# One group's normalised tokens transposed through DRAM and VectorE instead of TensorE

**Profiler page.** How to read it: one execution, slowest core, us unless ns; L and a number is a source line. 1 busy time by engine, 2 the same in 40 slices (tenths; PEclk the granted TensorE clock), 3 DMA queues, 4 the chain that set the end, 5 groups by cost and what they waited for, 6 DMA issues and landing times.

```text
span 97.9 us, 3181 instructions
## 1 busy us (share of the span) xinstructions
PE 91.8 (94%) x762; PEld 87.8 (90%) x762; DVE 69.7 (71%) x281; ACT 65.0 (66%) x192; POOL 60.3 (62%) x109
## 2 busy tenths in 40 slices
PE   5999999999999999999999999999999999999910
PEld 5996757999989999999999999999999999999900
DVE  2252495976560999798859947898589985978871
ACT  0735776784778889757984788489837567757600
POOL 4007976359999199839972979189408929405260
PEclk9999999999999999999999999999999999999999
DMA  1999999999998996787477979936464531030322
GB/s 41 281 308 315 207 306 388 320 309 375 384 412 307 371 305 140 203 254 126 113 211 142 245 194 371 371 123 184 135 192 114 159 123 46 0 107 0 109 59 57
DMA packets 24645, 20.56 MB, mean 210 GB/s; under 512 B 7986, under 2 KB 19506, under 8 KB 24498
## 3 DMA queue, kind: packets, MB, share of 16 engines
q1 hardware_dynamic: 24192, 20.08, 67.6%
q10 hardware_dynamic: 434, 0.27, 1.2%
HBM read 18.24 MB, written 2.10 MB: 208 GB/s over the span
## 4 chain that ended last, share of the span: by engine, by line
PE 87%; DVE 5%; issue 3%; POOLq 1%; POOL 1%; DVEq 0%
PE p_hid L476 27%; PE p_out L499 26%; PE p_last L449 7%; PE p_lo L412 6%; PE p_last L508 4%; PE p_t L465 3%; PE p_lo L439 3%; PE p_lo L440 2%; PE p_hi L420 2%; DVE tok L805 1%; PE p_hi L426 1%; PE p_t L392 1%; PE p_out L412 1%; PE p_out L420 1%; DVE stats L889 1%
## 5 line engine op out<-in xcount | busy, mean ns | idle before, releaser
L649 ACT ACTIVATE hidT<-p_hid,b_hid 128x128 f32<-128x128 f32 x128 | 36.6, 372 | 12.7 <-PE p_hid L476 11.8
L476 PE MATMUL p_hid<-x1T,w_hid 128*128 128x128 f32 x256 | 33.9, 275 | 0.0
L476 PEld LDWEIGHTS p_hid<-x1T,w_hid 128*128 128x128 f32 x256 | 31.1, 192 | 0.1
L499 PE MATMUL p_out<-wo_sb,hidT 128*128 x200 | 26.6, 276 | 0.1
L499 PEld LDWEIGHTS p_out<-wo_sb,hidT 128*128 128x128 f32 x200 | 24.3, 192 | 0.5 <-issue 0.5
L301 POOL TENSOR_TENSOR tok<-tok,b_last 128x128 f32<-128x128 f32 x32 | 13.6, 460 | 6.3 <-DMA b_last<-in_rows_dram 6.3
L306 POOL TENSOR_TENSOR rstd<-mv,minus_half 128x4 f32<-128x4 f32 x7 | 7.1, 1015 | 14.6 <-DVE mv L775 14.6
L330 POOL TENSOR_TENSOR rstd<-mv,minus_half 128x2 f32<-128x2 f32 x14 | 11.2, 801 | 7.0 <-DVE mv L801 6.9
L323 POOL TENSOR_TENSOR tok<-tok,bo_row 128x128 f32<-128x128 f32 x32 | 14.0, 467 | 1.2 <-DVE bo_row L846 1.2
L784 DVE TENSOR_SCALAR n_tok<-tok,mv,rstd 128x128 f32<-128x128 f32 x28 | 10.2, 426 | 1.4 <-POOL rstd L306 1.4
L315 POOL TENSOR_TENSOR tok<-n_tok,gb_row 128x512 f32<-128x512 f32 x8 | 10.2, 1270 | 0.9 <-DVE n_tok L759 0.8
(11 more groups left out here) (97 smaller groups left out, 113.2 us busy)
## 6 DMA issues: line engine op xcount, KB each, us to landing
w_hid<-in_wi_dram SPq DMA_DIRECT2D x32, 256.0 KB, 5.2
wo_sb<-in_wo_dram SPq DMA_DIRECT2D x1, 2048.0 KB, 9.6
tok<-in_x_dram SPq DMA_DIRECT2D x7, 256.0 KB, 5.0
out_dram<-tok SPq DMA_DIRECT2D x7, 256.0 KB, 3.1
w_first<-in_w_dram SPq DMA_DIRECT2D x20, 64.0 KB, 3.8
wo_early<-in_wo_dram SPq DMA_DIRECT2D x4, 256.0 KB, 7.3
x_blocks<-in_x_dram SPq DMA_DIRECT2D x12, 64.0 KB, 2.6
bo_row<-in_rows_dram SPq DMA_DIRECT2D x1, 512.0 KB, 7.7
```

The source lines that it names most:

```text
L476: mm = nc.tensor.matmul(p_hid[i % 2][:, k, :], w_hid[:, i % SLOTS, k * P:(k + 1) * P], x1T[:, i, :], start=True, stop=True)
L499: mm = nc.tensor.matmul(out_at, hidT[:, i % 2, k, :], second, start=(k == 0 and i < N - 1), stop=(k == KI - 1))
L649: nc.scalar.activation(hidT[:, i % 2, k, :], p_hid[i % 2][:, k, :], ACT.Gelu, bias=b_hid[:, bass.ds(e, 1), k]).then_inc(hidT_ready, 1)
```

**Timings so far.**

- time, median of 3 runs: 100.15 us (99.61 to 100.22)
- time of the profiled execution: 99.67 us
- its span: 97.9 us
- TensorE matmul busy: 91.8 us (94%)
- VectorE busy: 69.7 us (71%)
- ScalarE busy: 65.0 us (66%)
- GpSimd busy: 60.3 us (62%)
- DMA, stretch 50 to 60 us: 84% busy, 208 GB/s
- DMA, stretch 60 to 70 us: 69% busy, 225 GB/s
- the chain that ended last: PE 87%, DVE 5%, issue 3%

**Reference program.**

```python
def _L0_cond_ref(x, condition, ...):
    out_nr = _gelu(x @ w1_nr + b1_nr) @ w2_nr + b2_nr
    out_tsr = _gelu(x @ w1_tsr + b1_tsr) @ w2_tsr + b2_tsr
    h = _gelu(x @ w1_sr + b1_sr)          # 128 -> 256
    h = _gelu(h @ w2_sr + b2_sr)
    out_sr = h @ w3_sr + b3_sr
    y = x + where(c == 0, out_nr, where(c == 1, out_tsr, where(c == 2, out_sr, 0)))
    return (y - mean(y)) * rsqrt(var(y) + 1e-5) * gamma + beta

def _L1_cond_ref(x1, expert_idx, Wi, bi, Wo, bo, gamma, beta):
    h = _gelu(x1 @ Wi[expert] + bi[expert])
    r = h @ Wo[expert] + bo[expert] + x1
    return (r - mean(r)) * rsqrt(var(r) + 1e-12) * gamma[expert] + beta[expert]
```

**Change tried.** The normalised tokens of group 5 are stored to a DRAM scratch, gathered back as 32 x 32 blocks, and block-transposed by VectorE into `nT`, which ScalarE reads in place of `p_t`. The loads of input weights 20 to 23 are issued two before and two after the store to scratch, and the result stores come in another order among the loads.

```diff
+    BOUNCED = (5,)
+        n_dram = nc.dram_tensor("n_dram", [len(BOUNCED) * G, S, H], F32).ap()
+        n_blocks = sb("n_blocks", [P, len(BOUNCED), G, S])
+        nT = sb("nT", [P, G, S])
...
+            def bounce_out(n):
+                sp.wait_ge(n_ready, n * G + G)
+                sp.dma_start(n_dram[(n - 5) * G:(n - 4) * G].rearrange("n s h -> s n h"), n_tok[:, n % 2]).then_inc(n_bounced[n], 16)
+
+            def bounce_in(n):
+                sp.wait_ge(n_bounced[n], 16)
+                for b in range(P // B):
+                    cols = slice(b * B, b * B + B)
+                    sp.dma_start(n_blocks[cols, n - 5].rearrange("t n (m h) -> t (n m) h", h=B),
+                                 n_dram[(n - 5) * G:(n - 4) * G, :, cols].rearrange("n (m t) h -> t (n m) h", t=B)
+                                 ).then_inc(n_blocks_loaded[n], 16)
...
-            for g in range(1, NG):
-                if 2 <= g < NG - 2:
-                    load_w_hid((g + 2) * G, G)
-                if g < NG - 1:
-                    store((g - 1) * G, G)
+            load_w_hid(4 * G, G)
+            load_w_hid(5 * G, 2)
+            bounce_out(5)
+            load_w_hid(5 * G + 2, 2)
+            bounce_in(5)
+            store(0, G)
+            load_w_hid(6 * G, G)
+            store(G, G)
+            load_w_hid(7 * G, G)
+            store(2 * G, G)
+            for g in range(3, NG - 2):
+                store(g * G, G)
             store((NG - 2) * G, G)
...
-                    pe.wait_ge(x1T_copied, 2 * n - 2)
-                    transpose_n(n - 1)
+                    if n - 1 not in BOUNCED:
+                        pe.wait_ge(x1T_copied, 2 * n - 2)
+                        transpose_n(n - 1)
                     hidden(i + G)
...
             def copy_x1T(n):
-                act.wait_ge(x1T_done, 2 * n + 2)
-                nc.scalar.activation(group(x1T, n), p_t[:], ACT.Identity, bias=cols0[:, BETA:BETA + 1],
+                if n in BOUNCED:
+                    act.wait_ge(nT_turned, n - 5 + 1)
+                else:
+                    act.wait_ge(x1T_done, 2 * n + 2 if n < 5 else 2 * n)
+                nc.scalar.activation(group(x1T, n), nT[:] if n in BOUNCED else p_t[:], ACT.Identity, bias=cols0[:, BETA:BETA + 1],
                                      scale=cols0[:, GAMMA:GAMMA + 1]).then_inc(x1T_copied, 2)
...
                     gelu_hidden(i + 1, ex[1])
                     gelu_hidden(i + 2, ex[2])
+                    if n - 2 in BOUNCED:
+                        copy_x1T(n - 2)
                     gelu_fin(n)
                     gelu_hidden(i + 3, ex[3])
-                    copy_x1T(n - 1)
+                    if n - 1 not in BOUNCED:
+                        copy_x1T(n - 1)
...
+            def turn_n(n):
+                if n - 1 in BOUNCED:
+                    dve.wait_ge(x1T_copied, 2 * n)
+                dve.wait_ge(n_blocks_loaded[n], 16 * (P // B))
+                nc.vector.transpose(flat(nT), flat(n_blocks[:, n - 5])).then_inc(nT_turned, 1)
+
             def norm0(n):
                 par = n % 2
                 if n >= 2:
-                    dve.wait_ge(x1T_done, 2 * n - 2)
+                    if n - 2 in BOUNCED:
+                        dve.wait_ge(n_bounced[n - 2], 16)
+                    else:
+                        dve.wait_ge(x1T_done, 2 * n - 2)
                     dve.wait_ge(residual_ready, n - 1)
...
                 finish_pair(2 * g, ex)
+                if n - 1 in BOUNCED:
+                    turn_n(n - 1)
                 if n < NG:
                     norm0(n)
```

More of the change, by code:

```diff
@@ L115, in conditional_then_expert_layers @@
         xT_turned = sem("xT_turned")
+        n_bounced = {n: sem(f"n_bounced{n}") for n in BOUNCED}
+        n_blocks_loaded = {n: sem(f"n_blocks_loaded{n}") for n in BOUNCED}
+        nT_turned = sem("nT_turned")
         w_in_loaded = sem("w_in_loaded")
```

**After the run.** The kernel now needs 0.63% less time.

The changed kernel takes 99.5 us (median of 20 executions, 99.13 to 100.06) against 100.16 us for the kernel before on the same chips (20 executions, 99.61 to 100.48). The ratio is 0.9937 with a 95% interval of 0.9922 to 0.9952, that is 0.63 us less (0.48 to 0.78).

What follows compares the result with a forecast made beforehand. The prediction took TensorE to bound the kernel where the change acts: 100.15 us less 0.44 us for group 5's four transposes, with nothing for the added work, gives 99.7 us, range 99.1 to 100.5.

Steps and rivals of the forecast that it cites:

- TensorE bounds this stretch: Where the change acts, the chain of waits runs through TensorE's products without a gap worth naming.
- the transposes' share of the chain: On TensorE, group 5's four transposes hold 0.44 us of the chain, which the change takes off.
- TensorE waits for nothing that was added: Store, gathers, block transpose and later ScalarE copy all end before TensorE needs them, costing nothing on the path.
- the sum: Whole kernel: nothing added lies on the path, so -0.44 us, from 100.15 to 99.7 us.
- a term of zero for the added VectorE instruction: On VectorE before group 6's normalisation: the block transpose takes 0.71 us but adds nothing to the path.
- The store to scratch: Round trip's first leg, group 5's normalised tokens to DRAM: 3.5 us in the landing estimate, starting at 56.2 us.
- issuing and landing the gathers: Round trip's second leg, after the store: some 2 us to issue four gathers and 2.6 us to land.
- the blocks, expected at 64.3 us: End of the round trip: gathers landed at 64.3 us, before VectorE comes to the block transpose at 65.4 us.
- asked for no later than before: DMA order: input weights still to come are issued no later than before, as stores step back behind them.
- the margin of TensorE: Group 6 normalised at about 67.55 us, still over a microsecond ahead of its TensorE transposes at 68.80 us.
- The slower outcome: Round trip lands near 68 us, delaying VectorE; TensorE waits some 1.5 us, about 101.2 us; 11% for over 1% slower.

**Why the prediction was right in direction and place, and short in size.**

The forecast was 99.7 us, from 0.44 us saved; the kernel takes 99.5 us, and the ratio says 0.63 us saved (0.48 to 0.78).

The main cause is four transposes less on TensorE. The prediction said that TensorE bounds this stretch, and that the transposes' share of the chain is what their removal brings. This was right: with the four transposes left out and nothing put in their place, the kernel took 99.73 us against 100.16 us, 0.43 us less (0.20 to 0.66). In the traces, from group 4's to group 6's transposes on TensorE, 20.39 us before became 19.99 us there and 20.01 us in the changed kernel. The other way round, with the transposes put back into the changed kernel, the ratio to before rose from 0.9937 to 0.9968, which is 0.31 us, and the stretch had 20.39 us again. The Trainium skill, page "TensorE: Matmul & The Clock Gate", section "Part 4: PE-mode transpose", gives about 275 ns for a 128 x 128 transpose of bf16 in one kernel. These transposes are of f32, and the trace has 272 ns for one; but on the chain four of them hold 0.44 us, since they overlap, and it is this share that came back.

That TensorE waits for nothing that was added was right too. With the round trip's transfers taken out of the changed kernel, the ratio to before was 0.9929, against 0.9937 with them, which their intervals do not part. The new order of stores and weight loads alone gave 0.9994 (0.9975 to 1.0013), and left both stretches of the trace as they were.

The step that failed is the sum, "nothing of the added work lies on the path, and the sum is -0.44 us". It held a term of zero for the added VectorE instruction, which was thought to cost only slack, and that term is negative. The kernel before with nothing but one more block transpose on VectorE took 99.76 us against 100.31 us, 0.49 us less (0.18 to 0.80). The traces locate 0.16 us of it just ahead of VectorE's last scaling, which ends the chain. In each of the eight traces VectorE is held between the 447th and the 448th of its recorded instructions, whichever these are, and longer than for what they wait for. In the three kernels without the added instruction (before, transposes left out, order of transfers alone) this falls between the two waits of the last scaling, 0.42 us from start to start, and the last two scalings start 0.63 us apart. With one instruction more it falls behind the start of the scaling ahead, beside work that runs anyway, and they start 0.47 us apart; so it is in the changed kernel, with all loads issued ahead of its store, without its round trip, and in the kernel before with the spare block transpose. With two more, which is the changed kernel with the transposes put back, it falls ahead of the first of the two scalings, and the last one starts 0.09 us earlier than before, counted from group 6's transposes. So 0.38 us on TensorE and 0.16 us at the end, 0.54 us, is what the traces account for, inside the measured interval. That the forecast was only 0.2 us off is in part luck: nothing in it bounded this second part.

Two things stay open. Why VectorE is held at that place of its stream isn't shown. And the kernels that kept TensorE's transposes but had the extra instruction measured 0.32 us (0.14 to 0.50) and 0.49 us (0.18 to 0.80) less than before, of which their traces show 0.09 and 0.16 us; what there is beyond it was not located.

One term was mis-sized without harm. The store to scratch was put at 3.5 us and took 6.0 us; issuing and landing the gathers was put at 4.6 us and took 3.8 us. So the blocks, expected at 64.3 us, came at 65.9 us, after a wait of 0.87 us on VectorE. The 3.5 us rested on the median of all result stores, 3.1 us, though a store issued in the same place of the kernel before, at 55.45 us, had taken 6.3 us. The store had been issued right behind six loads of 256 KB. With two more loads put ahead of it, it was issued 2.77 us later (measured from group 4's transposes), took 3.4 us, and the gathers behind it went out 0.18 us later; that kernel ran at 0.9936 of before. The Trainium skill, page "DMA: Bandwidth & Descriptors", section "Queues, rings and completion order", says that on each DMA engine the descriptors of one issuing engine's queue are consumed in ring order. The traces agree: the store landed 0.76 us behind the load issued ahead of it in the changed kernel, 0.81 us with two more loads ahead, and 0.69 us with the transposes put back, where those loads landed earlier and the store took 4.1 us. So a store that leaves early stands behind the loads and gains little.

Two smaller steps were off as well, again without cost. The input weights were said to be asked for no later than before; the first load of group 6's was issued at 65.55 instead of 60.93 us, behind the round trip, and no product waited for it. And the margin of TensorE was 0.45 us (67.85 to 68.30 us), not the 1.25 us forecast: VectorE was later by its wait, and the forecast measured against the old place of group 6's transposes, 68.80 us, which itself comes some 0.4 us sooner once the four before them are gone. The slower outcome was thus nearer than the forecast made it, though none of the 20 executions took over 100.06 us.

**What to carry to other kernels.**

On an engine that is busy without a hole, a piece is worth its share of the chain (here 0.11 us a transpose) and not its duration (0.27 us). Work moved to an engine with slack was free here, as it ended before its reader. A time from issue to landing belongs to the queue at that moment: take it from a transfer with the same backlog (6.3 us here), not from the median of all (3.1 us). When a forecast removes work from the bounding engine, count the engine's later arrivals as sooner by that much. Below half a per cent, add or remove an idle instruction as a control before giving the whole difference to the idea: here one spare VectorE instruction brought 0.49 us and four transposes less brought 0.43 us, with intervals that do not part them.

**What the runs showed that was not expected.**

- One more block transpose of 0.7 us on VectorE made the kernel faster, 99.76 against 100.31 us, and took 0.16 us out of the last two scalings, 30 us behind it. It moved no work there: it moved the place where VectorE is held, which stays between the 447th and the 448th instruction, onto another pair.
- The same store of 256 KB took 6.0, 4.1 and 3.4 us to land in three traces, and in the first and the last of these the blocks were there at the same time, counted from group 4's transposes, though the issue was 2.77 us apart.
- With the order of transfers alone, one trace has TensorE waiting 0.4 us for the experts' output weights in front of the first mark, which the trace of the kernel before does not have. Its first mark stands 0.49 us later than before. Such a wait moves a single execution by nearly as much as the change does, so the times are compared by medians of many executions.
